# A two-layer decoder at eight cores: order of the weight splits around the end of the second layer, and the places of GpSimd's tiles

## The chip, the cores and the metric

The kernel runs on the 8 cores of one Trainium2 chip (trn2). Each core works on one element of a batch of 8, with the same program and no exchange between the cores; the weights are read by every core from HBM. The metric is the device time in microseconds of the slowest core, a median over runs. Everything is float32.

## The reference

One token stream `x` of 128 tokens by 512 features per batch element goes through six residual parts. Each takes a normalized `x` and adds its result:

```python
x = x + L0_attn(layernorm(x))            # 4-bit codes times scales, 32 heads of 128, 8 KV heads, RoPE, causal
x = x + L0_xattn(layernorm(x), context)  # rms norm inside, 32 heads of 128, own K/V per head, position bias, mask
x = x + L0_ffn(layernorm(x))             # 8 experts of rank 64, softmax gate, top 2
x = x + L1_attn(layernorm(x))            # 32 heads of 16, RoPE, causal ("narrow")
x = x + L1_xattn(layernorm(x), context)  # 32 heads of 128, 8 KV heads, biases
x = x + L1_ffn(layernorm(x))             # 512x512 and one of three rank-16 adapters, chosen by batch number
```

An attention is `softmax(q k^T * scale + mask) v`, then a product with the output weights. The adapter is chosen by counting how many of four start indices (`starts`) are at or below the core's batch number.

## The kernel before

**Blocks of weights.** The weights come in 58 blocks of 512 rows by 512 columns (1 MB, four tiles of 128x512, two halves of 128x1024 each). `block_order` writes them out in the order in which TensorE (PE) uses them. A block has a name (layer, kind, number): layers are SELFATT, CROSS0 (the second attention layer), "moe" (the experts, blocks a and b), NARROW, CROSS1 (the last attention layer) and "ffn"; kinds are q, k, v, o. An attention layer has eight steps of four heads; step s projects q (and in CROSS0 k and v) of its heads, and multiplies with the output block `o` of step s-2, since each step's softmax lags behind.

**A block's way.** SyncE (SP) issues the DMAs into one of `RAW_SLOTS = 5` raw slots, half a block at a time (`load`, L242). The codes of SELFATT are dequantized on VectorE (DVE, L1169). All later blocks are split into a high part in the format fp32r and a low rest: ScalarE (ACT) makes the high part of a half block (`high`, L255); the low part is raw minus high, on GpSimd (POOL) for the first `pool_tiles(n)` tiles (`low_gpsimd`, L265, 128x512 each), on VectorE for the rest (`low_vector`, L273). PE multiplies three times (high x high, high x low, low x high: `product`, L157 and L162) and then counts `used`. A split slot (5 of them) is free again when PE has used its block, a raw slot when its low parts are done: a load's first half waits for GpSimd where GpSimd has the first two tiles, its second half for VectorE.

**What sets the order.** Every engine has one queue, in the order in which its code is written; there is no planner. `high(task)`, `low(task)` and the Pool's `low(task)` work off all units up to `split_end(task)`, which for late blocks is the fifth block after the task; `hold=k` leaves the last k units for the next call. A unit is half a block on ScalarE, a tile on GpSimd, and a whole block in VectorE's `low`. If an earlier unit waits, all that is behind it in that queue waits too.

**GpSimd.** `pool_tiles` (L109) gives it 0, 1 or 2 tiles of a block: one of each `o`, of most `v` and of the first two `k` of CROSS0, none of its `q`, two of every block outside SELFATT and CROSS0. In CROSS0 its tiles of `v` and `o` start only once a given step's scores are masked (`pool_window`, L119). It also makes the norms' factors (`norm`, L1545), 1/sqrt by a power, and adds the rotated halves of q (`add_rotated`, L1542).

**The places that the change touches.** In CROSS0, VectorE's `cross_attention_step` (L1335) does in each step: copy the keys, normalize the previous step's probabilities (L1295, L1298, L1306), low parts, mask and row maximum (L1287, L1290), the low part of the attention output (L1271), low parts again. The last step, 7, is done in two halves of two heads (`TAILS`). In ScalarE's `attention` (L1026) the first two steps of CROSS0 have an order of their own. After CROSS0 come `add_y`, the experts' norm, the gate (a chain of some fifteen small VectorE instructions, L1446 to L1466, which ends with the scaled hidden values, `hidden_ready`), block moe b, the narrow norm, and the rotation of the narrow q and k (L1257, L1262, L1482). `choose_adapter` (L1383) is four small VectorE instructions on `starts`, called after step 3 of CROSS0; it is not needed before the end of the kernel.

## Time and profile before

| | us |
|---|---|
| three runs | 420.19 (median), 416.56, 421.91 |
| the profiled execution, its own time | 419.1 |
| its span on the slowest core (core 4), first to last instruction | 417.6 |
| spans of the cores | 406.9 to 417.6 |
| busy on core 4: PE / VectorE / ScalarE / GpSimd | 374.8 / 293.6 / 239.6 / 116.8 |
| DMA over the span | 90.49 MB, mean 217 GB/s |

The profiled execution spends 1.5 us outside the span, and its time is 1.1 us below the median of the three runs. Rows give a start in microseconds from the first instruction. A row that merges several instructions gives their common busy time. What stands in brackets is how long the engine had been idle before the row, and whose work ended that. "DMA share" is the mean busy share of the core's 16 DMA engines; "PEclk" is the granted TensorE clock as a share of full speed.

### The profile page before, as it was taken

What the parts mean: (1) busy time and instruction counts of PE and PEld (TensorE: products, weight loads), DVE (VectorE), ACT (ScalarE), POOL (GpSimd) and SP (SyncE); (2) the same over time, 40 slices, a digit from 0 to 9 for tenths busy, and PEclk for the clock granted to TensorE, in tenths of its full rate; (3) what the DMA queues carried; (4) which work ended last, traced back from release to release, by engine and by line L of the source; (5) the groups of instructions that cost most, each with busy time, mean ns of one, the idle gap of its engine ahead of it and who ended that gap; (6) DMA issues with size and microseconds to landing.
All of it is one profiled execution on the core that took longest, in us unless ns stands there. A gap on an engine that the chain in (4) does not pass through costs nothing.

```text
span 417.6 us, 6376 instructions; the slowest of 8 cores (406.9 to 417.6 us)
## 1 busy us (share of the span) xinstructions
PE 374.8 (90%) x1681; PEld 269.3 (64%) x1681; DVE 293.6 (70%) x441; ACT 239.6 (57%) x541; POOL 116.8 (28%) x96
## 2 busy tenths in 40 slices
PE   1899999999998688899899998687899989999996
PEld 1345555555565467688688886565668666777864
DVE  1488666777647768989858878675796357888733
ACT  4013444444664677878768878356384367888630
POOL 0012111111311110222020245853720086674501
PEclk9899999999999869999989999898999999999999
DMA  7999999998877999999999985993348037891000
GB/s 151 263 284 262 287 249 241 293 298 230 236 220 203 273 339 272 266 345 266 275 323 325 291 202 157 287 322 102 114 67 286 2 97 261 246 265 41 0 2 25
DMA packets 28754, 90.49 MB, mean 217 GB/s; under 512 B 4352, under 2 KB 5120, under 8 KB 28720
## 3 DMA queue, kind: packets, MB, share of 16 engines
q1 hardware_dynamic: 28720, 90.09, 74.4%
q8 instruction: 15, 0.25, 0.2%
q14 instruction: 19, 0.16, 0.1%
HBM read 89.81 MB, written 0.26 MB: 216 GB/s over the span
## 4 chain that ended last, share of the span: by engine, by line
PE 60%; DMA 14%; DVE 12%; issue 7%; ACT 4%; SPq 1%; DVEq 0%; POOL 0%; ACTq 0%; POOLq 0%
PE y_bank L173 8%; PE proj_bank L157 8%; DMA weights_raw<-weights_q 7%; PE proj_bank L173 7%; PE y_bank L157 6%; PE proj_bank L162 4%; PE score_bank L767 4%; DVE weights_split L273 4%; DMA weights_raw<-weights_o 3%; PE turn_bank L625 3%; PE y_bank L162 3%; PE outT_bank L789 3%; DMA weights_raw<-weights_v 3%; PE probsT_bank L625 3%; ACT weights_split L255 2%
## 5 line engine op out<-in xcount | busy, mean ns | idle before, releaser
L255 ACT ACTIVATE weights_split<-weights_raw 128x1024 fp32r<-128x1024 f32 x114 | 116.3, 1053 | 33.9 <-DMA weights_raw<-weights_v 13.1
L265 POOL TENSOR_TENSOR weights_split<-weights_raw,weights_split 128x512 fp32r<-128x512 f32 x67 | 94.6, 1435 | 144.0 <-DVE masked_scores L1287 84.1
L273 DVE TENSOR_TENSOR weights_split<-weights_raw,weights_split 128x1024 fp32r<-128x1024 f32 (+1 forms) x89 | 115.6, 1335 | 8.9 <-ACT weights_split L255 7.2
L173 PE MATMUL y_bank<-weights_raw,v_step 128*128 128x512 f32 x88 | 45.9, 610 | 0.0
L157 PE MATMUL proj_bank<-weights_split,xT 128*128 128x512 f32 x144 | 40.1, 423 | 4.6 <-ACT xT L952 3.4
L157 PE MATMUL proj_bank<-weights_split,contextT 128*128 128x512 f32 x160 | 41.8, 403 | 1.6 <-DVE v_step L1381 1.6
L157 PE MATMUL y_bank<-weights_split,outT 128*128 128x512 f32 x144 | 37.7, 404 | 0.6 <-ACT outT L991 0.4
L157 PEld LDWEIGHTS proj_bank<-weights_split,contextT 128*128 128x128 f32 x160 | 29.3, 188 | 9.4 <-issue 3.3
L157 PEld LDWEIGHTS proj_bank<-weights_split,xT 128*128 128x128 f32 x144 | 27.4, 200 | 10.7 <-issue 5.6
L982 ACT ACTIVATE probs<-score_bank,neg_max 128x128 f32<-128x128 f32 x74 | 26.2, 367 | 14.0 <-DVE neg_max L1290 13.9
L157 PEld LDWEIGHTS y_bank<-weights_split,outT 128*128 128x128 f32 x144 | 27.3, 192 | 8.3 <-issue 1.9
L173 PE MATMUL proj_bank<-weights_raw,v_step 128*128 128x512 f32 x64 | 31.2, 592 | 0.0
L1542 POOL TENSOR_TENSOR q_tok<-direct,crossed 128x512 f32<-128x512 f32 x9 | 11.5, 1275 | 65.5 <-DVE crossed L1248 65.1
L973 ACT ACTIVATE probsT<-probsT_bank 128x512 f32<-128x512 f32 (+1 forms) x24 | 13.8, 575 | 24.4 <-PE probsT_bank L625 24.4
L1290 DVE TENSOR_REDUCE neg_max<-score_bank 128x4 f32<-128x512 f32 (+1 forms) x19 | 12.8, 675 | 21.0 <-PE score_bank L767 19.3
L620 PE MATMUL proj_bank<-scales,row_choice 128*128 128x512 f32 x27 | 18.4, 681 | 9.5 <-DVE scales L1406 8.5
L173 PEld LDWEIGHTS y_bank<-weights_raw,v_step 128*128 128x128 f32 x88 | 16.3, 194 | 10.5 <-issue 8.9
L1169 DVE SCALAR_TENSOR_TENSOR weights_raw<-weights_raw,proj_bank 128x512 f32<-128x512 int32 x27 | 18.4, 681 | 5.9 <-DMA weights_raw<-weights_q 3.1
L162 PE MATMUL proj_bank<-weights_split,contextT 128*128 128x512 f32 x80 | 22.3, 400 | 0.0
L162 PE MATMUL y_bank<-weights_split,outT 128*128 128x512 f32 x72 | 21.7, 424 | 0.0
L625 PEld LDWEIGHTS probsT_bank<-ident,probs 128*128 128x128 f32 x104 | 12.2, 142 | 14.4 <-issue 13.5
L620 PE MATMUL turn_bank<-scales,row_choice 128*128 128x512 f32 x27 | 20.9, 773 | 0.0
(222 smaller groups left out, 645.0 us busy)
## 6 DMA issues: line engine op xcount, KB each, us to landing
weights_raw<-weights_q SPq DMA_DIRECT2D x50, 512.0 KB, 10.2
weights_raw<-weights_o SPq DMA_DIRECT2D x50, 512.0 KB, 9.4
weights_raw<-weights_k SPq DMA_DIRECT2D x24, 512.0 KB, 11.5
weights_raw<-weights_v SPq DMA_DIRECT2D x24, 512.0 KB, 9.8
head_mask<-in_position_bias SPq DMA_DIRECT2D x8, 256.0 KB, 9.6
head_mask<-in_scales SPq DMA_DIRECT2D x6, 256.0 KB, 11.0
kT_step<-in_scales SPq DMA_DIRECT2D x4, 256.0 KB, 10.1
weights_raw<-weights_moe_a SPq DMA_DIRECT2D x2, 512.0 KB, 9.1
```

The costliest lines, as they stand in the source:

```text
L157: pe.matmul(out, stationary(HI, kt), moving(part, kt), start=first and kt == 0 and part == HI, stop=False, skip_group_check=True)
L162: done = pe.matmul(out, stationary(LO, kt), moving(HI, kt), start=False, stop=last and kt == KT - 1, skip_group_check=True)
L173: done = pe.matmul(out, stationary(kt), moving(kt), start=first and kt == 0, stop=last and kt == KT - 1, skip_group_check=True)
L255: act.activation(self.split_tiles(n, HI, half * h, half * (h + 1)), self.raw_tiles(n, half * h, half * (h + 1)), ACT.Copy).then_inc(self.h ...
L265: pool.tensor_tensor(self.split_tiles(n, LO, t, t + 1), self.raw_tiles(n, t, t + 1), as_f32(self.split_tiles(n, HI, t, t + 1)), ALU.subtra ...
L273: dve.tensor_tensor(self.split_tiles(n, LO, a, z), self.raw_tiles(n, a, z), as_f32(self.split_tiles(n, HI, a, z)), ALU.subtract).then_inc( ...
L620: pe.matmul(bcast_bank(r), row_choice[:, row:row + 1].broadcast_to([128, 128]), scales[:, r // SCALE_ROWS, :], start=True, stop=True).then ...
L625: last = pe.transpose(bank[:, h * 128:(h + 1) * 128], tok[:, h * 128:(h + 1) * 128], ident[:])
L767: last = pe.matmul(bank[:, h * 128:(h + 1) * 128], qT[:, h, :], keys, start=not masks, stop=True, skip_group_check=True)
L973: act.activation(probsT[:, cols_of(heads)], turned_probs(layer, s, part)[0][:, cols_of(heads)], ACT.Copy)\
L982: last = act.activation(probs_slot(layer, s)[:, h * S:(h + 1) * S], src[:, h * S:(h + 1) * S], ACT.Exp, bias=neg_max[:, slot(layer, s), h: ...
L1169: dve.scalar_tensor_tensor(raw, raw.bitcast(I32), 8.0, row, ALU.subtract, ALU.mult)\
```

## The change

Five things are edited; PE's own order stays as it is.

1. **GpSimd at the end of CROSS0.** The blocks o6 and o7 of CROSS0 lose their GpSimd tile (`pool_tiles`), so VectorE has all of their low part. GpSimd's tiles of "moe" a wait until both halves of step 7's probabilities are normalized, those of "moe" b until the hidden values are scaled (`low_gpsimd`); and fewer tiles stand ahead of the norms' factors and of the narrow q's addition.
2. **VectorE at the end of CROSS0 and in the narrow norm.** The low part that followed step 7's row maximum comes after that step's normalizations; the low part that followed the wait for the narrow norm's factor comes before this wait.
3. **First steps of CROSS0.** On ScalarE two high parts move from ahead of that layer's norm to behind it, and three more behind the exponentials of step 0. On VectorE the low parts of step 0 and 1 move behind the row maxima.
4. **Last layer, steps 0 and 1.** VectorE takes the row maximum (and in step 1 the values) before the low part instead of after it.
5. **The adapter.** `starts` is loaded with the small tables early in SELFATT instead of with the bias rows at 125.47 us, and `choose_adapter` runs in step 4 of SELFATT.

GpSimd, from the second layer's norm to the last layer's norm. Before:

```order
L1553 TENSOR_TENSOR rstd<-var_eps,minus_half 128x1
L265 TENSOR_TENSOR weights_split<-weights_raw,weights_split 128x512 x24
L1553 TENSOR_TENSOR factor<-var_eps,minus_half 128x1
L265 TENSOR_TENSOR weights_split<-weights_raw,weights_split 128x512 x6
L1553 TENSOR_TENSOR factor<-var_eps,minus_half 128x1
L265 TENSOR_TENSOR weights_split<-weights_raw,weights_split 128x512 x2
L1542 TENSOR_TENSOR q_tok<-direct,crossed 128x512
L265 TENSOR_TENSOR weights_split<-weights_raw,weights_split 128x512 x4
L1553 TENSOR_TENSOR factor<-var_eps,minus_half 128x1
```

and now:

```order
L1560 TENSOR_TENSOR rstd<-var_eps,minus_half 128x1
L270 TENSOR_TENSOR weights_split<-weights_raw,weights_split 128x512 x18
L1560 TENSOR_TENSOR factor<-var_eps,minus_half 128x1
L270 TENSOR_TENSOR weights_split<-weights_raw,weights_split 128x512 x6
L1560 TENSOR_TENSOR factor<-var_eps,minus_half 128x1
L1549 TENSOR_TENSOR q_tok<-direct,crossed 128x512
L270 TENSOR_TENSOR weights_split<-weights_raw,weights_split 128x512 x10
L1560 TENSOR_TENSOR factor<-var_eps,minus_half 128x1
L1566 TENSOR_TENSOR x_stream<-x_stream,bias_o 128x512
```

The x24 became x18: o6's and o7's tile are gone, and moe b's two and narrow q's two stand behind the experts' factor. The x2 ahead of the addition to `q_tok` is gone, and the x4 behind it is now x10.

VectorE, from step 7's scores to its output in CROSS0 (`masked_scores` and `neg_max` are the row maximum by halves). Before:

```order
L273 TENSOR_TENSOR weights_split<-weights_raw,weights_split 128x512
L273 TENSOR_TENSOR weights_split<-weights_raw,weights_split 128x1024 x2
L1287 TENSOR_TENSOR masked_scores<-score_bank,head_mask 128x256
L1290 TENSOR_REDUCE neg_max<-masked_scores 128x2
L1287 TENSOR_TENSOR masked_scores<-turn_bank,head_mask 128x256
L1290 TENSOR_REDUCE neg_max<-masked_scores 128x2
L1271 TENSOR_TENSOR outT<-outT_bank,outT 128x512
L273 TENSOR_TENSOR weights_split<-weights_raw,weights_split 128x1024
L1295 RECIPROCAL inv_sum<-exp_sum 128x2
L1298 TENSOR_SCALAR inv_sum<-inv_sum,row_any 128x2
L1306 TENSOR_TENSOR probs<-probs,inv_sum 128x256
```

and now:

```order
L278 TENSOR_TENSOR weights_split<-weights_raw,weights_split 128x1024 x3
L1293 TENSOR_TENSOR masked_scores<-score_bank,head_mask 128x256
L1296 TENSOR_REDUCE neg_max<-masked_scores 128x2
L1293 TENSOR_TENSOR masked_scores<-turn_bank,head_mask 128x256
L1296 TENSOR_REDUCE neg_max<-masked_scores 128x2
L1277 TENSOR_TENSOR outT<-outT_bank,outT 128x512
L1301 RECIPROCAL inv_sum<-exp_sum 128x2
L1304 TENSOR_SCALAR inv_sum<-inv_sum,row_any 128x2
L1312 TENSOR_TENSOR probs<-probs,inv_sum 128x256
```

The low part (L273) that stood between `outT` and the first `inv_sum` is gone from there; it follows the second `probs` now. Ahead of the scores, a 128x512 has become a 128x1024.

ScalarE, around the norm of CROSS0 (the rows of `xT`) and the exponentials of its step 0 (`probs,exp_sum`). Before:

```order
L255 ACTIVATE weights_split<-weights_raw 128x1024 x6
L952 ACTIVATE xT<-turn_bank,ln_weight 128x128 x2
L952 ACTIVATE xT<-score_bank,ln_weight 128x128 x2
L968 ACTIVATE k_tok<-proj_bank 128x512
L255 ACTIVATE weights_split<-weights_raw 128x1024 x4
L966 ACTIVATE q_tok<-proj_bank,factor 128x512
L255 ACTIVATE weights_split<-weights_raw 128x1024
L1009 ACTIVATE qT<-turn_bank 128x512
L255 ACTIVATE weights_split<-weights_raw 128x1024 x4
L982 ACTIVATE probs,exp_sum<-masked_scores,neg_max 128x128 x4
```

and now:

```order
L256 ACTIVATE weights_split<-weights_raw 128x1024 x4
L958 ACTIVATE xT<-turn_bank,ln_weight 128x128 x2
L958 ACTIVATE xT<-score_bank,ln_weight 128x128 x2
L974 ACTIVATE k_tok<-proj_bank 128x512
L256 ACTIVATE weights_split<-weights_raw 128x1024 x4
L972 ACTIVATE q_tok<-proj_bank,factor 128x512
L256 ACTIVATE weights_split<-weights_raw 128x1024
L1015 ACTIVATE qT<-turn_bank 128x512
L256 ACTIVATE weights_split<-weights_raw 128x1024
L988 ACTIVATE probs,exp_sum<-masked_scores,neg_max 128x128 x4
L256 ACTIVATE weights_split<-weights_raw 128x1024 x4
```

Two of the x6 moved behind the norm, and what stood as x4 ahead of the exponentials is x1 there and x4 behind them.

The core of the diff:

```diff
 def pool_tiles(n):
     if layer == CROSS0:
-        return int(kind == "o" or (kind == "v" and i != 1) or (kind, i) in (("k", 0), ("k", 1)))
+        return int((kind == "o" and i < STEPS - 2) or (kind == "v" and i != 1) or (kind, i) in (("k", 0), ("k", 1)))
...
     def low_gpsimd(self, pool, end, hold=0):
...
+            for task, semaphore, count in ((("moe", "a", 0), self.probs_ready, 2 * STEPS + 1),
+                                           (("moe", "b", 0), self.hidden_ready, 1)):
+                if n == NUMBER[task] and t == 0:
+                    pool.wait_ge(semaphore, count)
...
@@ ScalarE, attention
                             if task == (CROSS0, "q", 0):
-                                high((CROSS0, "k", 1), hold=1)
+                                high((CROSS0, "k", 1), hold=3)
                                 queries_back(layer, 0)
+                                high((CROSS0, "k", 1), hold=2)
+                                exps(layer, 0)
                                 high(task)
-                                high((CROSS0, "v", 1), hold=1)
-                                exps(layer, 0)
-                            if task != (CROSS0, "q", 1):
-                                high(task)
+                            if task not in ((CROSS0, "q", 0), (CROSS0, "q", 1)):
+                                high(task, hold=2 * (task in ((CROSS0, "v", 0), (CROSS0, "k", 2))))
...
-            high((SELFATT, "o", STEPS - 1))
-            high((CROSS0, "k", 1), hold=3)
+            high((SELFATT, "o", STEPS - 1), hold=2)
...
@@ VectorE, cross_attention_step
-                    low((CROSS0, "k", 1))
-                if layer == CROSS0:
-                    if s >= 1:
-                        low(step_blocks(layer, s - 1)[-1])
+                    keys_of_step(1)
+                if (layer, s) == (CROSS0, 1):
+                    low((CROSS0, "q", 0))
+                if layer == CROSS0 and s >= 2:
+                    low(step_blocks(layer, s - 1)[-1])
...
-                    low((layer, "q", s))
+                    if s >= 2:
+                        low((layer, "q", s))
                 if (CROSS1, "v", 1) in step_blocks(layer, s):
                     values_back(1)
                 if s < STEPS and (layer, s) != (CROSS0, 0):
                     row_max(layer, s)
+                if layer == CROSS1 and s < 2:
+                    low((layer, "q", s))
...
-                if 2 <= s <= STEPS:
+                if 2 <= s <= STEPS and (layer, s) != (CROSS0, STEPS - 1):
                     low((layer, "o", s - 2))
...
@@ VectorE, the narrow norm
-            norm(NORM_OF[NARROW])
-
-            low(("moe", "b", 0), hold=2)
+            norm(NORM_OF[NARROW], before_factor=lambda: low(("moe", "b", 0), hold=2))
...
@@ GpSimd
                 for task in step_blocks(CROSS0, s):
-                    low(task)
+                    low(task, hold=2 * (s == STEPS) + 2 * (task == (CROSS0, "o", STEPS - 2)))
             norm(NORM_OF["moe"])
             low((CROSS0, "o", STEPS - 1))
-            for task in ("moe", "a", 0), (CROSS1, "k", 1):
-                low(task)
 
             norm(NORM_OF[NARROW])
+            add_rotated((NARROW, "q", 0), q_tok)
             low(("moe", "b", 0))
-            add_rotated((NARROW, "q", 0), q_tok)
```

## Rows read from the trace of the kernel before

**Rows 1.** By stretch: PE, PEld, DVE, ACT, POOL busy (instructions), PEclk, DMA share, GB/s
```profile
130.00:150.00 20.00, 12.69 (x52) 9.22 (x50) 14.89 (x23) 10.02 (x15) 1.06 (x2) 0.87 0.97 287
150.00:210.00 60.00, 55.03 (x278) 45.73 (x279) 52.12 (x67) 46.63 (x82) 9.36 (x7) 0.96 0.98 292
...
304.00:323.00 19.00, 18.25 (x116) 14.23 (x115) 15.36 (x22) 11.87 (x64) 1.56 (x2) 0.98 0.70 194
```

**Rows 2.** Who PE waited for, 130 to 210 us: us in total, times, longest
```profile
PE proj_bank L157 <- ACT xT L952: 3.4, 1, 3.4
PE turn_bank L625 <- ACT q_tok L966: 2.9, 1, 2.9
```

**Rows 3.** DMA issues, 150 to 208 us: count, KB each, median us to landing
```profile
weights_raw<-weights_q SPq DMA_DIRECT2D x8, 512.0 KB, 12.8
```

**Rows 4.** DMA issues, 133 to 136 us: count, KB each, median us to landing
```profile
weights_raw<-weights_q SPq DMA_DIRECT2D x2, 512.0 KB, 17.8
```

**Rows 5.** ScalarE in order of time: start us, us, ..., [idle before <- releaser]
```profile
134.50 1.06 ACT L255 ACTIVATE weights_split<-weights_raw 128x1024 fp32r<-128x1024 f32 x1 [6.02 <-DMA weights_raw<-weights_v]
...
146.05 0.67 ACT L966 ACTIVATE q_tok<-proj_bank,factor 128x512 f32<-128x512 f32 x1
```

**Rows 6.** VectorE in order of time: the last of the four adapter instructions
```profile
200.95 0.16 DVE L1390 TENSOR_TENSOR adapter_on<-begun_count,adapter_number 128x3 f32<-128x3 f32 x1
```

**Rows 7.** VectorE, 255 to 268 us, by shape: xcount | busy us, mean ns
```profile
L273 DVE TENSOR_TENSOR weights_split<-weights_raw,weights_split 128x1024 fp32r<-128x1024 f32 x2 | 4.2, 2116 | 0.0
L1306 DVE TENSOR_TENSOR probs<-probs,inv_sum 128x256 f32<-128x256 f32 x2 | 2.7, 1372 | 0.2
L1298 DVE TENSOR_SCALAR inv_sum<-inv_sum,row_any 128x2 f32<-128x2 f32 x2 | 2.0, 977 | 0.2
...
L1287 DVE TENSOR_TENSOR masked_scores<-turn_bank,head_mask 128x256 f32<-128x256 f32 x1 | 0.4, 415 | 0.0
```

**Rows 8.** VectorE, 225 to 243 us, by shape, GpSimd mostly idle
```profile
L273 DVE TENSOR_TENSOR weights_split<-weights_raw,weights_split 128x1024 fp32r<-128x1024 f32 x7 | 8.5, 1219 | 0.3 <-ACT weights_split L255 0.3
...
L1298 DVE TENSOR_SCALAR inv_sum<-inv_sum,row_any 128x4 f32<-128x4 f32 x1 | 0.2, 230 | 0.1
```

**Rows 9.** GpSimd in order of time, end of the second layer
```profile
255.53 12.24 POOL L265 TENSOR_TENSOR weights_split<-weights_raw,weights_split 128x512 fp32r<-128x512 f32 x8 [7.41 <-DVE masked_scores L1287]
...
280.74 2.52 POOL L265 TENSOR_TENSOR weights_split<-weights_raw,weights_split 128x512 fp32r<-128x512 f32 x2 [2.15 <-ACT weights_split L255]
```

**Rows 10.** PE in order of time, end of the second layer
```profile
261.95 0.41 PE L625 MATMUL probsT_bank<-ident,probs 128*128 128x128 f32 x2 [2.10 <-DVE probs L1306]
264.57 0.66 PE L625 MATMUL turn_bank<-ident,probs 128*128 128x128 f32 x2 [2.21 <-DVE probs L1306]
...
268.40 2.10 PE L157 MATMUL y_bank<-weights_split,outT 128*128 128x512 f32 x8 [0.18 <-ACT outT L991]
```

**Rows 11.** VectorE in order of time, the gate of the experts
```profile
280.93 1.14 DVE L1461 TENSOR_SCALAR share<-key,best_key,best 128x8 f32<-128x8 f32 x1
282.17 1.11 DVE L1464 TENSOR_TENSOR shares<-share 128x8 f32<-128x8 f32 x1
```

**Rows 12.** PE in order of time, from the gate to the narrow attention
```profile
284.36 0.79 PE L625 MATMUL turn_bank<-ident,direct 128*128 128x128 f32 x4 [2.17 <-DVE direct L1466]
...
286.20 2.97 PE L157 MATMUL y_bank<-weights_split,outT 128*128 128x512 f32 x8 [0.20 <-issue]
...
300.03 0.30 PE L903 MATMUL turn_bank<-ident,k_tok 128*128 128x128 f32 x1 [1.08 <-DVE k_tok L1482]
```

**Rows 13.** ScalarE in order of time, before the narrow attention's norm
```profile
290.25 2.01 ACT L255 ACTIVATE weights_split<-weights_raw 128x1024 fp32r<-128x1024 f32 x2 [1.12 <-PE y_bank L162]
```

**Rows 14.** DMA issues, 278 to 288 us: count, KB each, median us to landing
```profile
weights_raw<-weights_q SPq DMA_DIRECT2D x2, 512.0 KB, 4.7
```

**Rows 15.** VectorE in order of time, after the narrow norm
```profile
294.60 2.17 DVE L273 TENSOR_TENSOR weights_split<-weights_raw,weights_split 128x1024 fp32r<-128x1024 f32 x1 [0.86 <-POOL factor L1553]
```

**Rows 16.** PE in order of time, second step of the last layer
```profile
348.37 2.08 PE L157 MATMUL proj_bank<-weights_split,xT 128*128 128x512 f32 x8 [1.04 <-DVE v_all L1397]
```

26 lines of the change are left out of this document (14 added, 12 removed).

## The prediction

> **What bounds the kernel now.** I read the windows by stage first, then PE's waits, then each engine's timeline around them. From 130 to 210 us PE is busy 12.69 + 55.03 of 80 us, while the DMA engines are 97 and 98% busy [rows 1]: the stage lacks weights. A half block issued there lands 12.8 us later in the median [rows 3] and around 134 us even 17.8 us later [rows 4]; at 0.5 MB each and some 290 GB/s that is three to four megabytes on their way, so almost every raw slot is waiting for HBM. PE's two largest waits there are 3.4 us for ScalarE's `xT` and 2.9 us for its `q_tok` [rows 2]. Both come from ScalarE's queue: at 134.50 it had stood 6.02 us in front of a high part whose weights had not landed, and `q_tok` comes only at 146.05, behind four more such parts [rows 5].
>
> From 255 to 300 us it is the opposite: PE waits for VectorE's small steps. GpSimd does eight tiles in a row from 255.53 [rows 9], and under them VectorE's instructions take longer: `inv_sum` 977 ns against 230 ns with GpSimd mostly idle, `probs` 1372 ns where a 128x256 instruction on a PSUM input took 415 ns in the same stretch, a 128x1024 low part 2116 against 1219 ns [rows 7, 8]. PE waits 2.10 and 2.21 us for the two halves of `probs` [rows 10] and then 2.17 us for the gate's `direct` [rows 12].
>
> **The change part by part.** Each term is what PE gains at the place where it next waits.
>
> *The adapter.* Four instructions, of which the last took 0.16 us [rows 6], each waiting for the one before it, so some 0.27 us apiece and 1.1 us in all, leave CROSS0, where VectorE's time is hidden behind the DMA, and enter SELFATT, where PE waits for dequantized tiles little. What is late there is one scale row for PE: at most 1.1 us, I take 0.4; the small DMA gone from SP's queue just ahead of CROSS0's weights gives about as much back. Sum 0, bounds -1.1 to +0.4.
>
> *First steps of CROSS0.* With the two high parts behind the norm, `xT` comes 3.4 us earlier, and with q1's instead of k2's parts ahead of it `q_tok` comes some 3.5 us earlier. Taken alone that is up to 6.3 us (3.4 + 2.9). But the weights of the later steps come no sooner for it: in 80 us the DMA engines were unused 0.03 x 20 + 0.02 x 60 = 1.8 us [rows 1]. PE gets ahead, and gives it back at the next late block. v2's and q2's high parts now stand behind the exponentials, which can hold their slots 1 us longer. I take +0.8; bounds -1.0 and +6.3, nearest to the 1.8 us of unused DMA.
>
> *Last step of CROSS0.* Before, VectorE's work between the last `outT` and the second half's `probs` was one low part under contention (some 1.9 us, it ends 1.9 us after `outT`), twice `inv_sum` and twice `probs`. Now the low part is behind, and GpSimd starts only after the second `probs`. That takes out 1.9 + 2 x (0.98 - 0.23) + 2 x (1.37 - 0.42) = 5.3 us; both halves are then ready before PE, which waits from 2.10 us before 261.95, that is from 259.85, asks. PE's chain: transposes at 259.8 and 260.2 instead of 261.95 and 264.57, four low products, the products with the values at 261.4, and o7 at 262.4 instead of 268.40 [rows 10]: 6.0 us. On the other side o6's and o7's halves grow from 128x512 to 128x1024 on VectorE, 2 x 0.54 us; o7's falls into VectorE's idle time ahead of the scores, o6's stands ahead of step 6's `probs`, for which PE waits already: 0.6 us. Term +5.4; bounds +2.7 (half of it, if the ScalarE parts between decide) and +6.0.
>
> The Trainium skill ("SBUF — State Buffer", who interferes with whom) has the port pair that VectorE and GpSimd share as a lock held for a whole instruction, asked for by VectorE's instructions with two SBUF inputs. Rows 7 and 8 agree: `inv_sum` and `probs`, with all inputs in SBUF, stretch, and the PSUM-fed 128x256 at 415 ns does not.
>
> *The gate.* `share` and `shares` took 1.14 and 1.11 us [rows 11]; instructions of their kinds and as small took 0.23 us [rows 8] and 0.16 us [rows 6] elsewhere, so 1.9 us come off once GpSimd is idle, most of PE's 2.17 us wait. But moe b's two tiles now start only with the hidden values and take 2.5 us [rows 9], where PE before took 1.84 us from its transpose to moe b [rows 12]; so it waits some 0.7 us, and of the 1.9 us 1.2 arrive at moe b. And moe b's raw slot is free only then: the first half of CROSS1's q1, issued then, lands 4.7 us later [rows 14] and its high part stands in ScalarE's queue ahead of the narrow norm's `xT`, as it did before [rows 13], when it had long landed. That costs about 0.7 us more. Term +0.5; bounds -1.5 and +1.9.
>
> *The narrow norm.* The low part of 2.17 us behind the factor [rows 15] goes into the wait for it, the rotation then starts with its projection, and PE's 1.08 us wait for `k_tok` [rows 12] is gone. Term +1.1, bounds 0 and +1.1 (what is late next is `q_tok` on GpSimd, which has nothing ahead of it now).
>
> *The narrow attention.* GpSimd's ten tiles behind `q_tok`, 10 x 1.26 = 12.6 us and more [rows 9], now run beside it; before only four did. VectorE is busy 15.36 of 19 us there, PE 18.25 [rows 1], so it has little spare. Two more of its low parts overlap, 0.9 us each (2116 - 1219 ns) [rows 7, 8], and PE has about a microsecond of slack. Term -0.4, bounds -1.8 and 0. By the skill's lock ("SBUF — State Buffer", two separate sides) each of these may wait out a whole tile, which would make it up to 2.5 us for two; the rows' 0.9 us each are what I count with.
>
> *Last layer.* The row maximum ahead of the low part brings step 0's `probs` sooner, and the values ahead of it remove a wait of 1.04 us [rows 16]. But the same low parts then stand ahead of step 2's `probs`, which leaves VectorE done at about the same moment as before. Term +0.4, bounds -0.5 and +1.0.
>
> The sum: 0 + 0.8 + 5.4 + 0.5 + 1.1 - 0.4 + 0.4 = 7.8 us. The profiled execution took 419.1 us (span 417.6), so 411.3 by its measure; it lies 1.1 us below the median of the runs, 420.19, which gives **412.4 us**.
>
> **The rivals.** *The first steps deliver.* If the DMA engines' busy share hides room (a share counts a slow packet like a quick one), PE keeps what it gains at 134 to 150 us: 4 us instead of 0.8, 409.2 us. For it: PE waits 6.3 us there, and SP would issue the next loads sooner. Against it: shares of 97 and 98% [rows 1].
>
> *The held tiles give it back.* The last step gains only its two waits, 4.3 - 0.6 = 3.7 us instead of 5.4, the gate's term is -1.0, the narrow attention's -1.5 and the last layer's 0: 0.8 + 3.7 - 1.0 + 1.1 - 1.5 = 3.1, 417.1 us. For it: every tile kept away from one chain runs beside the next, and VectorE has least room in the narrow attention. Against it: there it reads mostly PSUM.
>
> *A late block in ScalarE's queue, slower than before.* Place: q1 of CROSS1 ahead of the narrow norm's `xT`. Each microsecond that its first half lands later than 4.7 us is one of PE's. It decides from 4.7 + 7.8 = 12.5 us on; at the 17.8 us of rows 4 it costs 13.1 us and leaves +5.3: 425.5 us. For it: such landings exist, and the 8 cores come by at different times. Against it: the DMA engines are little used there, and before the half blocks issued between 278 and 288 us landed in 4.7 us in the median [rows 14].
>
> *The change doesn't do what it says.* VectorE's slow rows at 257 to 264 us have another cause than GpSimd's tiles. Then only the moved low part (1.9 us), the narrow norm (1.1) and 0.8 count: 416.4 us. The plain comparison of rows 7 and 8 speaks against it.
>
> **How the numbers follow.** The forecast case has 0.50 and reaches from 409.5 to 415.5 us; the first steps deliver 0.20; the held tiles give it back 0.18; a late block 0.06; no effect of GpSimd's tiles 0.06. Two per cent of 420.19 are 8.4 us, about what a measurement of this kernel can tell from no change: faster means under 411.8 us. That is most of the first rival (0.17) and some 0.4 of the forecast case (0.20): 0.37. Slower by over 2%, over 428.6, needs the late block at its worst: 0.04. The rest, 0.59, is within. The range goes from 406.5 (all of the 6.3 us at the first steps: 412.4 - 5.5 = 406.9) to 418.5 us (the second rival with the lower bounds of the gate and the last layer), which leaves out the late block.
>
> **What would show it.** Right: in CROSS0's last step `inv_sum` at about 0.23 and `probs` at 0.42 us, no PE wait for either, o7's first product some 5.4 us nearer to the step's scores; `shares` at 0.16 us and no wait for `direct`, a wait of about 1 us ahead of moe b; a ScalarE wait for q1's weights of 1 to 2 us ahead of the narrow norm's `xT`; no wait for `k_tok`; low parts of 1.8 to 2.3 us in the narrow attention; and by 210 us at most 1 us gained, with longer waits for weights between 150 and 210 us. Wrong: if PE is 3 us or more ahead at 210 us, the DMA was not the bound; if the stretch from step 7's scores to o7 is not 4 us shorter, the contention was not the cause; if the narrow attention is over 2 us longer, the held tiles cost what they saved.

## The result, and the profile after

The changed kernel takes 415.1 us (median of 20 runs, 410.75 to 418.79) against 418.8 us of the kernel before on the same chip (20 runs). The ratio is 0.990, with a 95% interval from 0.9865 to 0.9929: 4.3 us less (3.0 to 5.7), real and under two per cent. On a second chip it was 0.994 [0.9905, 0.9973]. Forecast were 412.4 us, in a range from 406.5 to 418.5. In some executions the cores of one die show a lower granted clock and the time is longer: ratios, and means over "compared runs", leave these out, while medians hold them all.

To see where the time went, I compare the start of the same matmul in each trace: PE runs its 1681 matmuls in the same order in every kernel here, so that number 700 is the same product in all. The stretches below are named by core 4's times before, and each number is the mean over the eight cores of that stretch in us, in one profiled execution of each kernel.

```
                        0-133 133-209 209-253 253-268 268-286 286-302 302-323 323-331 331-414   all
before                  131.8    73.6    42.2    15.4    18.2    15.6    21.0     8.7    82.6 409.1
changed                 132.9    72.7    42.8     9.3    16.9    16.1    22.2     8.2    82.2 403.3
changed, second chip    131.6    74.0    42.8     9.3    16.8    15.6    22.2     8.1    82.5 402.9
```

The mean of the cores gains 5.8 and 6.2 us in these executions, nearly all of it between 253 and 268. The slowest core gains less. The first lines of the profile after, of the cores' spans:

```profile
core 0: 401.3 us, clock 0.987
core 1: 413.6 us, clock 0.970
...
core 3: 401.1 us, clock 0.985
```

Core 1 sets the time, 12.5 us behind core 3. All rows of after below are core 1's. The first steps of the second layer on it, PE's waits from 133 to 190 us, and four windows (columns as in [rows 1]):

```profile
PE outT_bank L787 <- ACT probsT L979: 5.5, 2, 5.2
PE turn_bank L631 <- ACT q_tok L972: 2.3, 1, 2.3
```

```profile
133.00:151.00 18.00, 16.17 (x73) 12.42 (x71) 15.01 (x24) 11.73 (x23) 1.20 (x3) 0.91 1.00 300
151.00:171.00 20.00, 16.34 (x86) 12.90 (x85) 18.28 (x22) 17.21 (x27) 3.90 (x3) 1.00 0.99 298
171.00:188.00 17.00, 12.47 (x54) 10.80 (x55) 10.77 (x15) 11.61 (x22) 2.54 (x2) 0.80 0.97 284
188.00:206.00 18.00, 18.00 (x98) 15.13 (x97) 16.15 (x21) 13.41 (x24) 2.60 (x2) 1.00 1.01 278
```

The 3.4 us for `xT` [rows 2] are gone, PE is busy 16.17 of the first 18 us, and the DMA engines are as full as before. What PE was ahead is lost in the third window, where it is busy 12.47 of 17 us. ScalarE's timeline shows how:

```profile
166.82 0.67 ACT L972 ACTIVATE q_tok<-proj_bank,factor 128x512 f32<-128x512 f32 x1
168.89 1.06 ACT L256 ACTIVATE weights_split<-weights_raw 128x1024 fp32r<-128x1024 f32 x1 [1.41 <-DMA weights_raw<-weights_k]
170.14 1.06 ACT L256 ACTIVATE weights_split<-weights_raw 128x1024 fp32r<-128x1024 f32 x1 [0.19 <-DMA weights_raw<-weights_k]
...
173.84 1.06 ACT L256 ACTIVATE weights_split<-weights_raw 128x1024 fp32r<-128x1024 f32 x1 [1.20 <-DMA weights_raw<-weights_o]
174.80 0.58 ACT L979 ACTIVATE probsT<-probsT_bank 128x512 f32<-128x512 f32 x1
```

The third window has the granted clock at 0.80, too. `probsT`, for which PE waits 5.2 us, stands behind four high parts, and ScalarE stands idle 1.41, 0.19 and 1.20 us for their weights: 2.8 us of the delay are late weights, the rest is the order of the queue. In the mean of the cores PE was 4.7 us ahead at 160 us (156.2 against 151.5), and 0.2 us behind at 209.

The layer's last step went as planned. VectorE, GpSimd and PE, answering [rows 7, 9, 10]:

```profile
255.91 0.23 DVE L1304 TENSOR_SCALAR inv_sum<-inv_sum,row_any 128x2 f32<-128x2 f32 x1
256.25 0.43 DVE L1312 TENSOR_TENSOR probs<-probs,inv_sum 128x256 f32<-128x256 f32 x1
```

```profile
257.81 7.80 POOL L270 TENSOR_TENSOR weights_split<-weights_raw,weights_split 128x512 fp32r<-128x512 f32 x4 [11.28 <-DVE probs L1312]
...
274.62 8.65 POOL L270 TENSOR_TENSOR weights_split<-weights_raw,weights_split 128x512 fp32r<-128x512 f32 x6 [6.55 <-ACT weights_split L256]
286.90 1.44 POOL L1560 TENSOR_TENSOR factor<-var_eps,minus_half 128x1 f32<-128x1 f32 x1 [3.63 <-DVE var_eps L1226]
292.08 1.29 POOL L1549 TENSOR_TENSOR q_tok<-direct,crossed 128x512 f32<-128x512 f32 x1 [3.73 <-DVE crossed L1268]
293.33 14.36 POOL L270 TENSOR_TENSOR weights_split<-weights_raw,weights_split 128x512 fp32r<-128x512 f32 x10
```

```profile
258.11 0.38 PE L631 MATMUL probsT_bank<-ident,probs 128*128 128x128 f32 x2
258.33 0.38 PE L631 MATMUL turn_bank<-ident,probs 128*128 128x128 f32 x2
...
260.73 2.10 PE L157 MATMUL y_bank<-weights_split,outT 128*128 128x512 f32 x8 [0.18 <-ACT outT L997]
```

`inv_sum` has 0.23 us where it had 0.98, `probs` 0.43 where it had 1.37, and the waits of 2.10 and 2.21 us for the two halves are gone.

At the gate, core 1 has no wait for moe b's tiles, but five of the eight cores have one, of 1.28 to 1.33 us. Core 1's `neg_top` and first `key`, with GpSimd idle, and core 2's moe b product behind such a wait:

```profile
269.19 0.16 DVE L1456 TENSOR_TENSOR neg_top<-neg_top,factor 128x1 f32<-128x1 f32 x1
270.54 0.23 DVE L1465 SCALAR_TENSOR_TENSOR key<-prob,best,rank_first 128x8 f32<-128x8 f32 x1
```

```profile
274.75 3.30 PE L157 MATMUL y_bank<-weights_split,outT 128*128 128x512 f32 x8 [1.28 <-POOL weights_split L270]
```

GpSimd's six tiles from 274.62 now reach to 283.3, into the narrow norm. VectorE, ScalarE and PE of core 1 there:

```profile
281.57 1.99 DVE L1194 SCALAR_TENSOR_TENSOR centered<-row_sum,x_stream 128x256 f32<-128x256 f32 x2
```

```profile
282.99 1.06 ACT L256 ACTIVATE weights_split<-weights_raw 128x1024 fp32r<-128x1024 f32 x1 [2.21 <-DMA weights_raw<-weights_q]
284.22 1.06 ACT L256 ACTIVATE weights_split<-weights_raw 128x1024 fp32r<-128x1024 f32 x1 [0.17 <-DMA weights_raw<-weights_q]
285.19 0.37 ACT L963 ACTIVATE xT<-turn_bank 128x256 fp32r<-128x256 f32 x1
```

```profile
282.30 0.41 PE L655 MATMUL turn_bank<-ident,centered 128*128 128x128 f32 x2 [0.72 <-DVE centered L1194]
283.70 0.41 PE L655 MATMUL score_bank<-ident,centered 128*128 128x128 f32 x2 [0.99 <-DVE centered L1194]
...
285.70 3.33 PE L157 MATMUL proj_bank<-weights_split,xT 128*128 128x512 f32 x8 [1.35 <-ACT xT L963]
```

```profile
284.00:288.00 4.00, 2.65 (x10) 1.86 (x9) 2.34 (x6) 1.66 (x4) 1.10 (x1) 0.77 0.98 354
```

PE stops three times, for 0.72, 0.99 and 1.35 us. In the 4 us window around the third stop the granted clock is 0.77 in the mean, that is partly the lower level of 1.2 GHz, and the projection takes 3.33 us. It was as slow, 3.17 and 3.04 us, on cores 4 and 5; before it took 2.08 or 2.09 us on every core. Core 0, which did not wait for `xT`, ran it in 2.01 us, with a granted clock of 1.00, that is 2.4 GHz:

```profile
277.81 2.01 PE L157 MATMUL proj_bank<-weights_split,xT 128*128 128x512 f32 x8
```

In the narrow attention, answering [rows 8, 15], VectorE's first two low parts beside GpSimd's ten tiles:

```profile
298.61 2.06 DVE L278 TENSOR_TENSOR weights_split<-weights_raw,weights_split 128x1024 fp32r<-128x1024 f32 x1
301.79 2.31 DVE L278 TENSOR_TENSOR weights_split<-weights_raw,weights_split 128x1024 fp32r<-128x1024 f32 x1
```

### The profile page after: what moved, and what is told of

Same layout as the page of the kernel before. It is cut to its first block, busy times and chain, and to the rows that moved or that the text cites. A ratio compares the mean times of both kernels' runs of the same rounds, so it can differ in the third digit from the quotient of the medians.

```text
span 413.6 us, 6369 instructions; the slowest of 8 cores (401.1 to 413.6 us)
## 1 busy us (share of the span) xinstructions
PE 375.3 (91%) x1681; PEld 269.1 (65%) x1681; DVE 289.6 (70%) x441; ACT 240.2 (58%) x541; POOL 118.1 (29%) x94
## 4 chain that ended last, share of the span: by engine, by line
PE 65%; DMA 11%; DVE 10%; issue 6%; ACT 4%; SPq 2%; POOL 1%; DVEq 0%; ACTq 0%; POOLq 0%
PE proj_bank L157 11%; PE y_bank L173 8%; PE proj_bank L173 7%; DMA weights_raw<-weights_o 6%; PE proj_bank L162 5%; PE y_bank L157 5%; PE score_bank L773 5%; DVE weights_split L278 5%; DMA weights_raw<-weights_q 5%; PE outT_bank L795 3%; PE turn_bank L631 3%; PE y_bank L162 3%; PE probsT_bank L631 3%; PE outT_bank L787 2%; ACT weights_split L256 2%
## 5 line engine op out<-in xcount | busy, mean ns | idle before, releaser
L157 PE MATMUL proj_bank<-weights_split,contextT 128*128 128x512 f32 x160 | 43.6, 416 | 1.3 <-DVE weights_split L278 1.2
L157 PE MATMUL y_bank<-weights_split,outT 128*128 128x512 f32 x144 | 37.3, 401 | 0.4 <-ACT outT L997 0.4
L157 PEld LDWEIGHTS proj_bank<-weights_split,contextT 128*128 128x128 f32 x160 | 30.3, 195 | 9.8 <-issue 3.6
L1549 POOL TENSOR_TENSOR q_tok<-direct,crossed 128x512 f32<-128x512 f32 x9 | 11.5, 1278 | 69.2 <-DVE crossed L1254 65.4
L162 PE MATMUL proj_bank<-weights_split,contextT 128*128 128x512 f32 x80 | 22.2, 399 | 0.0
L162 PE MATMUL y_bank<-weights_split,outT 128*128 128x512 f32 x72 | 20.8, 411 | 0.0
## 6 DMA issues: line engine op xcount, KB each, us to landing
weights_raw<-weights_k SPq DMA_DIRECT2D x24, 512.0 KB, 12.5
```

Source lines behind the costliest of these rows:

```text
L157: pe.matmul(out, stationary(HI, kt), moving(part, kt), start=first and kt == 0 and part == HI, stop=False, skip_group_check=True)
L162: done = pe.matmul(out, stationary(LO, kt), moving(HI, kt), start=False, stop=last and kt == KT - 1, skip_group_check=True)
```

## The experiments

Twelve runs, on three chips; a ratio is always to the kernel before on the same chip (mean of its compared runs 415.0 us on the first, 419.1 on the second, 418.4 on the third). Stretches are means of the cores as in the table above. At full bytes the stretch from 133 to 209 us took 71.1 to 73.9 us in three kernels with the old order in it and 72.2 to 74.0 us in seven with the new one, so a difference under 3 us between two executions says nothing there. The means of the three and of the seven are the same, 72.9 us.

### The first steps alone, and the change without them (first chip)

"First steps alone" is the kernel before with the diff's parts in ScalarE's queue of the second layer and ahead of it, and in `cross_attention_step` of VectorE for steps 0 and 1. "Without" is the changed kernel with these parts taken back, of which the core on ScalarE is:

```
-                                high((CROSS0, "k", 1), hold=3)
+                                high((CROSS0, "k", 1), hold=1)
                                 queries_back(layer, 0)
-                                high((CROSS0, "k", 1), hold=2)
-                                exps(layer, 0)
                                 high(task)
+                                high((CROSS0, "v", 1), hold=1)
+                                exps(layer, 0)
...
+            high((CROSS0, "k", 1), hold=3)
             attention(CROSS0)
```

> The kernel before with the new order of the first steps of CROSS0 alone. If HBM bounds the stage to 210 us: PE is some 5 us ahead at the first attention product of CROSS0, at most 1 us ahead at 210 us, and the time is within 1 us of before. If the first steps deliver: 3 to 5 us faster than before.

> The changed kernel with the old order of the first steps of CROSS0. If HBM bounds that stage: the time of the changed kernel within 1 us, that is 3.5 to 5 us faster than before. If the first steps deliver, or if their running ahead is what spreads the cores apart: 1 us or less faster than before in the first case, 5 us or more in the second.

Measured: alone 1.006 [1.0023, 1.01], 417.5 us in the mean of eight compared runs; without 0.987 [0.9822, 0.9924], 410.0 us, three compared runs. PE's 133 to 209: 72.5 us alone, 71.1 us without; from 209 to the end 204.2 and 197.9 us (before 203.7). So the whole gain is in the rest of the change, and the first steps by themselves are a loss of 1 to 4 us by the first ratio. No stretch of the traces shows where that loss lies, the 1.4 us between 72.5 and 71.1 being within the scatter. The rival that they deliver is out.

### A quarter of the bytes (first chip)

The kernel before and the changed one, each loading a quarter of every weight tile from block v1 of the second layer to that layer's end; the rest of each tile keeps what its slot held, so the outputs are not the layer's, while all instructions stay:

```
+                src = self.dram[layer, kind][i, :, a * TILE:z * TILE]
+                if layer == CROSS0 and n >= NUMBER[CROSS0, "v", 1]:
+                    to, src = to[:, 0:TILE // 2], src[:, 0:TILE // 2]
-                sp.dma_start(to, self.dram[layer, kind][i, :, a * TILE:z * TILE])...
+                sp.dma_start(to, src)...
```

> The kernel before, but each half block of the weights of CROSS0 from v1 on is loaded by a quarter of its bytes only; the rest of the raw slot keeps what it held, so the result of that layer is another. DMA share in 150 to 210 us falls under 0.5. If HBM is the bound there, this kernel is 8 to 15 us faster than before; if PE and VectorE are, under 4 us.

> The changed kernel with the same quarter loads in CROSS0. If HBM takes back what the first steps gain, the gap to the kernel before with quarter loads is the 4.3 us of the full change plus 3 to 5 us, 7 to 9 us in all; if something else takes it back, the gap stays at 4 to 6 us.

The window 133 to 206 us of the changed kernel with a quarter of the bytes:

```profile
133.00:206.00 73.00, 67.80 (x345) 55.04 (x344) 66.50 (x83) 58.91 (x104) 12.71 (x11) 0.98 0.39 102
```

and of the first steps alone, all bytes, on the same chip:

```profile
133.00:206.00 73.00, 62.63 (x310) 50.51 (x308) 62.35 (x84) 55.91 (x94) 10.21 (x9) 0.95 0.99 315
```

The stretch from 133 to 209 us, on this one chip:

```
                    order before   order changed
all bytes               71.1           72.5
a quarter               68.6           67.4
```

With the DMA engines 39% busy instead of 99%, the new order is worth 1.2 us in one execution of each; with all bytes the two orders have the same mean, 72.9 us. The bytes themselves cost 4.3 us in the old order and 5.5 in the new one (72.9 less 68.6 and 67.4). The cores also move together: their stretches lie within 1.0 us (old order) and 2.0 us (new order) of each other, against 4.8 in the new order with all bytes.

Neither expectation on the time was met as it stood. The kernel before has one compared run with a quarter of the bytes, 409.2 us, that is 5.8 us less than with all: between the 8 of the one theory and the 4 of the other. The changed kernel took 405.6 us (0.977 [0.9711, 0.9822]), so the gap between the two is some 4 us (5.2 us in the mean of the cores of the profiled pair), as the theory said by which something else than HBM takes the gain back, and not 7 to 9. So the forecast's picture, 6.3 us won and given back to the DMA, doesn't hold: without the DMA's limit the new order wins 1.2 us, and five of the 6.3 are missing all the same, because the same two waits have successors in the queue. The four high parts behind the exponentials (3.88 us of ScalarE's time on core 1 of the changed kernel) now stand ahead of step 1's `q_tok`:

```profile
PE turn_bank L634 <- ACT q_tok L975: 2.3, 1, 2.3
```

That is the longest wait of core 1, from 133 to 206 us, in the changed kernel with a quarter of the bytes.

### Reads ahead of the high parts (second chip; with a quarter of the bytes, third)

```
                                 exps(layer, 0)
-                                high(task)
+                                high(task, hold=2)
...
                                 read_task(task)
+                            if task == (CROSS0, "q", 2):
+                                probs_back(layer, 1)
+                                queries_back(layer, 2)
...
-                    early = layer == CROSS0 and s < 2
+                    early = layer == CROSS0 and s < 3
```

The changed kernel itself ran beside it:

> The changed kernel once more, on the same chip as the three kernels below, so that they can be compared with it. Its 20 runs so far gave 0.990 of the kernel before [0.9865, 0.9929], the kernel without the first-steps edits 0.987 and these edits alone 1.006. Expected 0.985 to 0.995 of before. A rival, that the chip matters and not the order, would have it outside of that.

> The changed kernel, with two pieces moved in ScalarE's queue of the second layer: in step 1 the read of q_tok stands ahead of two of the four high parts that now precede it, and in step 2 probsT and qT stand directly behind the read of q_tok, ahead of the high parts whose weights are still on their way. Theory A (ScalarE's queue gives the gain back: PE waited 2.3 us for q_tok on every core and 3.4 to 5.2 us for probsT behind late weights): the two waits fall below 1 us, the stretch from PE's 151 to 205 us (mean of the cores 54.1 us in the changed kernel, 49.2 before) falls by 3 us or more, and the time by 2 to 4 us against the changed kernel. Theory B (the weights' arrival sets the pace in these steps whatever stands in the queue; with a quarter of the bytes both orders of the stage took 5 us less): the waits only change place, to projections that wait for weights_split, and the time is within 1 us of the changed kernel.

> The kernel with the two reads moved ahead (e9) and, as in the earlier pair, only a quarter of each weight tile's bytes loaded for the second layer's blocks from v1 on. With all bytes, the changed kernel, the one with the reads ahead and the one without the first-steps edits all had PE at the same point, 205.6, 205.4 and 204.9 us (mean of the cores), though the waits of 2.3 us for q_tok and 1.2 to 4.0 us for probsT were gone in the second. Theory (the arrival of weights sets the end of these steps): with a quarter of the bytes the reads ahead do count, PE's stretch from 133 to 209 us, 67.4 us in the changed kernel with a quarter of the bytes, falls by 1.5 us or more, to 66 us or less. Rival (it is the chain through ScalarE and VectorE that refills any gap, bytes or not): 67 us or more.

Measured: the changed kernel 0.994 [0.9905, 0.9973], with the reads ahead 0.989 [0.9847, 0.9932]; 415.6 and 414.5 us in the mean of the compared runs. PE's waits of the second from 133 to 208 us, core 1:

```profile
PE outT_bank L787 <- ACT probsT L979: 4.8, 3, 2.7
PE proj_bank L157 <- DVE v_step L1394: 2.0, 2, 1.7
...
PE turn_bank L631 <- ACT q_tok L972: 0.4, 1, 0.4
```

The 2.3 us for `q_tok` became 0.4, and 2.0 us for `v_step` and later ones for `probsT` took its place: PE reached its 209 us point at 205.6 in the changed kernel, 205.4 with the reads ahead, and 204.9 in a kernel with the old order on the same chip. The waits only changed place, as theory B had it. Three points 0.7 us apart are within the scatter, though, and don't show by themselves that the arrival of weights sets them. With a quarter of the bytes, on the third chip, the stretch was 67.0 us (67.4 without the reads ahead, on the first), over the 66 that the theory asked for: even with weights at hand the chain through ScalarE and VectorE fills the gap, which was the rival's forecast. Its time was 0.966 of before [0.9605, 0.9714], with two compared runs. Both limits lie close together: late weights cost some 4 to 6 us in each order, and the three orders differ by 1.6 us without them. No order of this stage that was tried paid.

### q1's high parts behind the narrow norm (second chip)

One line of the changed kernel; and the same in the changed kernel without its first steps:

```
             high((CROSS1, "k", 1))
-            high(("moe", "b", 0))
 
             norm(NORM_OF[NARROW])
```

> The changed kernel, but on ScalarE the high parts of the last layer's block q1 (called for by moe b) come behind the narrow layer's norm instead of ahead of it. In the changed kernel ScalarE waited there 2.2 us for the DMA of q1, and PE then 1.35 us for ScalarE's xT and ran its projection of 2.09 us at the lower clock in 3.33 us. Theory (that wait is on the path): PE's stretch from the last moe product to the narrow scores gets 1.5 to 2.5 us shorter, the time 1 to 2.5 us. Rival (the wait is covered by VectorE's norm, which is slowed by GpSimd anyway: 1.99 us for the centering product): under 0.5 us.

> The changed kernel with the first-steps edits taken back (0.987 of before by itself) and with q1's high parts behind the narrow norm. If both effects are real and lie one behind the other: 0.982 to 0.985 of before, the fastest so far. If q1's place gives nothing: 0.987 again.

Measured: 0.984 [0.9785, 0.9896] and 0.986 [0.9811, 0.9907]. Both beat the changed kernel on that chip (0.994); the second has the better base, six compared runs, mean 413.2 us against 415.6. But the trace doesn't give q1's place the credit. From 268 to 302 us the first took 32.4 us, the changed kernel there 32.4 as well. PE of the first, core 1, and its window:

```profile
279.40 0.41 PE L655 MATMUL turn_bank<-ident,centered 128*128 128x128 f32 x2 [0.94 <-DVE centered L1193]
280.81 0.66 PE L655 MATMUL score_bank<-ident,centered 128*128 128x128 f32 x2 [1.00 <-DVE centered L1193]
...
281.69 3.14 PE L157 MATMUL proj_bank<-weights_split,xT 128*128 128x512 f32 x8
```

```profile
280.00:284.00 4.00, 3.19 (x9) 2.64 (x10) 3.43 (x7) 2.57 (x4) 1.41 (x2) 0.59 0.91 270
```

The wait for `xT` is gone, as expected, and the projection runs slowly all the same (clock 0.59), behind the two stops for `centered`. It took over 3 us on four of this kernel's cores, on two of the changed kernel's on this chip, and on one of the second kernel's, so one execution of each doesn't settle what q1's place is worth. The time's difference of 3 us rests on three compared runs and no stretch shows it; it stays open. Without the first steps the ratio is 0.987 with q1 ahead of the norm (first chip) and 0.986 with q1 behind it.

### Each wait on GpSimd taken away (third chip)

```
-            for task, semaphore, count in ((("moe", "a", 0), self.probs_ready, 2 * STEPS + 1),
-                                           (("moe", "b", 0), self.hidden_ready, 1)):
+            for task, semaphore, count in ((("moe", "a", 0), self.probs_ready, 2 * STEPS + 1),):
```

In the second kernel moe b's entry stays, and moe a's is out.

> The changed kernel without one of the two waits on GpSimd: moe b's tiles no longer wait for the scaled hidden rows. The wait puts 10 tiles, 14.35 us of GpSimd, beside the narrow attention, where VectorE's low parts took 2.06, 2.31 and 1.75 us instead of 1.21 and PE's stretch was 22.2 us against 21.0 before. Theory (GpSimd's held tiles slow VectorE in the narrow attention): without the wait fewer tiles are left for it, the stretch falls to 21.0 to 21.6 us, but the gate and moe stretch (17.0 us in the changed kernel) gets longer by 0.5 to 1.5 us; the time within 1 us of the changed kernel. Rival (the tiles are held by ScalarE's high parts anyway, so the wait does nothing): no stretch moves by more than 0.2 us.

> The changed kernel without the other wait on GpSimd: moe a's tiles no longer wait for the last probs of the second layer. Theory (the gain of the last step comes from tiles taken out of GpSimd in two ways, two of its blocks having no tile there, and moe a's being held): the stretch from 253 to 268 us, 9.3 us in the changed kernel and 15.4 before, gets longer by 1 to 3 us, and the time with it. Rival (the tiles that the two o blocks no longer give to GpSimd are the whole of it, and moe a's are ready too late to matter): 9.3 to 9.6 us, and the time the same within 0.5 us.

moe b free: 0.9875 [0.9834, 0.9917], three compared runs. VectorE and PE of core 1, and the window of its moe b product:

```profile
268.59 0.15 DVE L1454 TENSOR_REDUCE neg_top<-probsT_bank 128x1 f32<-128x8 f32 x1
268.85 1.07 DVE L1455 TENSOR_TENSOR neg_top<-neg_top,factor 128x1 f32<-128x1 f32 x1
...
271.11 1.30 DVE L1464 SCALAR_TENSOR_TENSOR key<-prob,best,rank_first 128x8 f32<-128x8 f32 x1
272.53 0.16 DVE L1468 TENSOR_REDUCE best_key<-key 128x1 f32<-128x8 f32 x1
...
285.62 0.76 DVE L1193 SCALAR_TENSOR_TENSOR centered<-row_sum,x_stream 128x256 f32<-128x256 f32 x2
```

```profile
277.75 1.09 PE L630 MATMUL turn_bank<-ident,direct 128*128 128x128 f32 x4 [3.95 <-DVE direct L1474]
...
279.88 3.75 PE L157 MATMUL y_bank<-weights_split,outT 128*128 128x512 f32 x8 [0.20 <-issue]
...
287.27 2.09 PE L157 MATMUL proj_bank<-weights_split,xT 128*128 128x512 f32 x8
```

```profile
279.88:283.60 3.72, 3.72 (x9) 2.95 (x10) 1.57 (x2) 2.94 (x6) 0.00 (x0) 0.50 0.85 303
```

The six tiles now run beside the gate: `key` took 1.30 us instead of 0.23, PE waited 3.95 us, and the moe product behind it took 3.75 us instead of 2.10, at a granted clock of 0.50. The reductions between, with one input, kept their 0.15 and 0.16 us, while `neg_top`'s product of 128x1 took 1.07 instead of 0.16. By the Trainium skill ("SBUF — State Buffer", two separate sides) a VectorE instruction with two SBUF inputs, or in a mode that takes both ports, has to wait for the port pair that GpSimd's tile holds for its whole length. The rows agree for `key` and `neg_top` and for the reductions. `share`, with one tensor and two numbers per partition as inputs, took 0.88 us instead of 0.29, so it is not two-tensor instructions alone that stretch. In return `centered` took 0.76 us instead of 1.99 and the projection 2.09. Over the cores 268 to 286 us became 19.6 us (16.2 and 16.7 in the two other kernels of this chip), 286 to 302 15.4 (16.6 and 16.2). In these stretches the wait is worth about 2 us on balance (3 less 1), with the price of the tiles shifted from one small chain to the next. The whole time doesn't show that: 0.9875 without the wait is no worse than the changed kernel's 0.990 and 0.994 on the two other chips, and the changed kernel did not run on this one. What the wait is worth in the metric stays open. That the narrow attention would get shorter was wrong: 22.2 us again, with ten tiles again behind `q_tok`. They are there by GpSimd's written order (factor and rotation ahead of the tiles), not by the wait. Core by core, the stretch from 291.6 to 322.7 us took 30.8 to 31.7 us before, 31.3 to 35.8 in the changed kernel, and 31.3 to 32.1 with moe b free. So holding moe b's tiles is what sets the cores apart in this stretch.

moe a free: 0.994 [0.9897, 0.9983], six compared runs. 209 to 253 us took 44.6 us (43.4 and 43.9 in the two others), 253 to 268 us 9.7 (9.3). GpSimd, core 1:

```profile
241.94 2.94 POOL L269 TENSOR_TENSOR weights_split<-weights_raw,weights_split 128x512 fp32r<-128x512 f32 x2 [2.06 <-ACT weights_split L256]
248.43 2.52 POOL L269 TENSOR_TENSOR weights_split<-weights_raw,weights_split 128x512 fp32r<-128x512 f32 x2 [3.55 <-ACT weights_split L256]
```

The tiles run a step earlier and cost there, 1.1 to 1.6 us in all. The theory asked for 1 to 3 us in the stretch from 253 to 268, which got 0.4. The larger part of the last step's gain is therefore kept without this wait: what is left to carry it are the two o blocks without GpSimd tiles and the moved low part. No run takes these two apart.

### The last layer's edit taken back (third chip)

```
-                    if s >= 2:
-                        low((layer, "q", s))
+                    low((layer, "q", s))
...
-                if layer == CROSS1 and s < 2:
-                    low((layer, "q", s))
```

> The changed kernel with the last layer's edit taken back (the low parts of the first two q blocks stand again where they stood). The stretches of its first two steps are 15.4 and 6.2 us in the changed kernel, 17.2 and 4.7 before. Theory (the edit moves a wait from one stretch to the next and gives 0.2 to 0.4 us in all): 17.2 and 4.7 us again, the time the same within 0.5 us. Rival (what is won in the first stretch is real, and the second is long for another reason, GpSimd's tiles): 17.2 and 6.2 us, the time 1.5 us longer.

Its two stretches were 17.2 and 4.7 us (changed 15.4 and 6.3, before 17.2 and 4.7), the theory's numbers: the edit moves a wait and gives 0.2 us there. Its two compared runs, 412.3 and 416.3 us, can't resolve that.

## Why the prediction came out as it did

Forecast was a gain of 7.8 us; measured were 4.3. The two times lie only 2.7 us apart (412.4 and 415.1), because the kernel before came to 418.8 us over 20 runs where the forecast started from 420.19 over three: that much of the nearness is luck. The measured gain is nearer to the 3.1 us of the rival "the held tiles give it back". By its parts that rival was wrong on the last step (3.7) and the gate (-1.0), and right on the narrow attention (-1.5 against -1.2). The terms, in us gained, against the mean of the cores in the two executions of the changed kernel:

```
term                          forecast   measured
the adapter, up to 133            0      -1.1, +0.2
first steps, 133 to 209         +0.8     +0.9, -0.4
last step, 209 to 268           +5.4     +5.5, +5.5
the gate, 268 to 286            +0.5     +1.3, +1.4
the narrow norm, 286 to 302     +1.1     -0.5,  0.0
the narrow attention            -0.4     -1.2, -1.2
the narrow layer's end, 323-331    0     +0.5, +0.6
last layer, 331 to 414          +0.4     +0.4, +0.1
sum                             +7.8     +5.8, +6.2
```

The +0.5 and +0.6 from 323 to 331 were not forecast, and no run explains them.

- **Right: the last step.** All its parts show (the instructions of 0.23 and 0.43 us, o7's product 6.1 us nearer to the step's scores), and the wider low parts cost their 0.6 us ahead of it. It was read from rows of the same small instructions with GpSimd busy and idle, and that comparison carried. Of its causes, holding moe a's tiles turned out to be the smaller.
- **The gate and the norm, by place.** The gate's +0.5 holds 0.7 us of loss for the late q1, which would arrive in the stretch 286 to 302. By place the forecast was +1.2 and +0.4, measured are +1.3, +1.4 and -0.5, 0.0: the gate was sized well and the norm was not. The forecast wait ahead of moe b did come, 1.28 to 1.33 us on five of eight cores where 0.7 was counted. But PE's wait of 2.17 us for `direct`, read on core 4, stood on three cores only before the change; on the other five the product ahead of it ran at 3.44 to 3.76 us instead of 2.1 and hid it. The sum left the clock out, so a part of this agreement is luck.
- **Mis-reasoned: the first steps.** Full DMA engines were the reason to count 0.8 us instead of 6.3, and the rival that counted 4 is refuted. But with a quarter of the bytes the order is worth 1.2 us and not 6.3, so the bound held mostly for another reason than the one given. With all bytes the order is worth nothing in the mean (72.9 us both ways), and its ratio alone is 1.006: at the bound of -1.0 or beyond it, on the other side of zero from the value taken. What I had missed is that 3.88 us of high parts then stand ahead of step 1's `q_tok`, a wait of 2.3 us on every core, bytes or not.
- **Failed: the narrow norm.** The wait for `k_tok` shrank from 1.08 to 0.21 us and the low part was gone, so most of the 1.1 us was there. But moe b's tiles, held for the gate's sake, run beside `centered`, which takes 1.99 us instead of 0.76, and behind PE's stops the projection ran at the lower clock on three cores, 3.33 us on core 1 instead of 2.01. In the forecast these tiles had a price for moe b and for q1's late load alone, not for the norm's VectorE. Taking their wait away gave 1 us back there and cost 3 at the gate.
- **Mis-sized: the narrow attention.** -1.2 instead of -0.4. Two low parts of 2.06 and 2.31 us were forecast (1.8 to 2.3); a third of 1.75 came on top, and PE's slack was less than the microsecond that I gave it.
- **The late q1** did happen, as a ScalarE wait of 2.21 us on core 1 (1 to 2 forecast) and of up to 4.15 us on core 6. Moving it away changed no stretch beyond the scatter.
- **From the mean to the slowest core.** I set a sum made on core 4 against the time of the slowest of eight. The mean over the cores fell by 6.2 us in the profiled pair, but by 4.4 over the eight compared runs of the second chip (412.7 to 408.3), and the slowest core by 3.5 (417.6 to 414.0). In the profiled execution core 1 waited 5.2 us for `probsT` in one place, and lost 1.7 us to the clock in the narrow projection (3.33 + 1.45 us for its two groups of matmuls, 2.01 + 1.08 on core 0). The spread of the DMA stage is no novelty: its 133 to 209 us took 69.2 to 76.4 us on the eight cores before and 69.1 to 76.1 after. What is new is the spread from 291.6 to 322.7 us, 4.5 us instead of 0.9. Over the compared runs the slowest core lies 5.7 us above the mean in the changed kernel and 4.9 before on the same chip, but 4.2 with moe b free (three runs) and 4.0 before on that chip. Why the profiled executions lie below their own mean (406.7 against 408.3 us over the cores on the second chip) is open.
- **A chance without a sum.** The 0.04 for "slower by over 2%", over 428.6 us, was put on the late block at its worst, which comes to 425.5.

The kernel without the first steps and with q1 behind the norm (413.2 us, 0.986) is the one to keep by these runs; against the changed kernel on its chip (415.6 us, 0.994) it is 2.3 us faster in the mean, and the two intervals just touch.

## What to carry to other kernels

Compare the same instruction with its neighbour engine busy and idle: such rows predicted a gain of 5.5 us to 0.1. Read a wait on every core before it goes into the sum: the one for `direct` stood on three of eight. And compare how far the cores lie apart in each stage before and after, since the slowest one sets the time. When tiles are held back from one chain of small instructions, list what VectorE does in every microsecond into which they now fall, since the price only moves. And where the DMA engines are full, try an edit of the order with the bytes cut: it tells what the order is worth at most.

## What was not expected

- Between 268 and 302 us most cores ran one of three products slowly: moe a's, moe b's or the narrow projection (2.8 to 3.8 us instead of 2.1). Before, it was exactly one on each of the eight cores, and never the projection. In the changed kernel seven cores had one and core 1, the slowest, had two: moe a's 3.38 and the projection's 3.33 us.
- Where moe b's tiles run decides which. In the ten profiled executions that hold them for the hidden values, the projection was slow on 32 of 80 cores. In the four that don't (before, the first steps alone, before with a quarter of the bytes, moe b free) it was slow on none of 32. With moe b free, moe b's product was slow on seven of eight cores instead.
- Removing one of three stops (`xT`, 1.35 us) did not restore the projection: 3.14 us on core 1 behind the two others, of 0.94 and 1.00 us. Yet core 0 of the changed kernel stood about as long for `centered` (0.89 and 1.00 us) and ran it in 2.01 us. What separates the two is open.
- With a quarter of the bytes in one stage the eight cores' times for it lie between 66.2 and 68.2 us, with all bytes between 69.8 and 74.6 (same order, same chip): the DMA-bound stage spreads the cores.
